# Reordering the opening of one attention, and the loads and first store of another

### What does this kernel compute?

```python
# attention A (a gated running sum), x normalised before
xc = conv1d(x, conv_w, groups=C, padding=(3, 0)) + conv_b      # 4 taps
qk = einsum('btc,ec->bte', xc, qk_w).reshape(B, T, H, D)       # 256 columns
q  = qk / maximum(sqrt(sum(qk * qk, -1)), 1e-12)
v  = einsum('btc,ec->bte', xc, v_w)
g  = sigmoid(einsum('btc,ec->bte', xc, g_w) + g_b)
state = (v * cos(t * freqs) + v * shifted(q)) * g
decay = gamma ** t
mem = cumsum(state * decay, axis=1) / (decay + 1e-06)
out = layernorm(einsum('bte,ce->btc', mem * q, o_w)) * ln_g + ln_b

# attention B (causal softmax attention), x normalised before
Q, K, V = heads(x @ Wq.T), heads(x @ Wk.T), heads(x @ Wv.T)    # 16 heads of 8
Q, K = rope(Q), rope(K)
logits = where(causal, Q @ K.T / sqrt(8), -inf)
out = (softmax(logits) @ V) @ Wo.T
```

### What was edited?

In attention A, ScalarE computes the Ln and Exp of the decay table inside the loop over chunks, at k = 1, and no longer behind the loop; its first sigmoid and square come ahead of the copy of the turned output weights. TensorE does the first gate and query, then the turning of the output weights, then the second gate, then their folding; the first query waits for six of the eight normalised chunks and not for all. VectorE's order of normalised chunks, convolutions, angles and decay tables is new. In attention B the 24 rows of a load are ordered by channel and then part, where they were ordered by part and then channel, for queries and keys alike; the first 32 channels (group 0) of the first batch are stored by transfers of their own, the loads of group 0 wait for those alone and are issued ahead of the store of the other 96 channels.

```diff
--- before.py
+++ after.py
@@ -976,7 +976,7 @@
                     if n:
                         pe.wait_ge(q_ready, 2 * (n - 1) + h + 1)
                     else:
-                        pe.wait_ge(n_out, NCH)
+                        pe.wait_ge(n_out, NCH - 2)
                     pe.matmul(qk_ps[:, h, :], Wq[:, c, :], XC[:, b, half(h)], start=True, stop=True).then_inc(qk_mm, 1)
 
             def square_sum(n):
@@ -1036,17 +1036,17 @@
                 if 0 <= k - 2:
                     norm_mean(k - 2)
             pe.wait_ge(s_w, 16 * N_W)
+            gate(0)
+            query(0)
             pe.wait_ge(n_out, NCH)
             for c in range(CT):
                 last = pe.transpose(v_ps[:, 0, c * P:(c + 1) * P], Wo[:, c, :], ident[:, :])
             last.then_inc(wo_turned, 1)
-            gate(0)
-            query(0)
+            gate(1)
             pe.wait_ge(wo_copied, 1)
             for c in range(CT):
                 last = pe.matmul(v_ps[:, 1, c * P:(c + 1) * P], WoT[:, c, :], keep["centre"][:, :], start=True, stop=True)
             last.then_inc(wo_mm, 1)
-            gate(1)
             square_sum(0)
             value(0)
             for w in WINDOWS:
@@ -1151,6 +1151,11 @@
                 if k < NCH:
                     act.wait_ge(xt, k + 1)
                     act.activation(X[:, half(k)], e_ps[:, k % 2, :], ACT.Copy).then_inc(xe, 1)
+                if k == 1:
+                    act.wait_ge(s_tab, TABLES)
+                    act.activation(rdecay[:, :, :], decay[:, :, :], ACT.Ln, bias=tiny[:, :]).then_inc(s_rln, 1)
+                    act.wait_ge(s_rln, 1)
+                    act.activation(rdecay[:, :, :], rdecay[:, :, :], ACT.Exp, scale=-1.0).then_inc(s_rexp, 1)
                 if 0 <= k - 1 < NCH:
                     norm_square(k - 1)
                 if 0 <= k - 2:
@@ -1161,15 +1166,11 @@
                     act.wait_ge(s_w, 16 * N_W)
                 if k >= 5 and k % 2:
                     first_tap((k - 5) // 2)
-            act.wait_ge(s_tab, TABLES)
-            act.activation(rdecay[:, :, :], decay[:, :, :], ACT.Ln, bias=tiny[:, :]).then_inc(s_rln, 1)
-            act.wait_ge(s_rln, 1)
-            act.activation(rdecay[:, :, :], rdecay[:, :, :], ACT.Exp, scale=-1.0).then_inc(s_rexp, 1)
+            sigmoid(0)
+            square(0)
             act.wait_ge(wo_turned, 1)
             act.activation(WoT[:, :, :], v_ps[:, 0, 0:CT * P].rearrange("p (c n) -> p c n", c=CT), ACT.Copy)\
                .then_inc(wo_copied, 1)
-            sigmoid(0)
-            square(0)
             sigmoid(1)
             first_tap(NB - 1)
             act.wait_ge(wo_mm, 1)
@@ -1282,15 +1283,18 @@
                                          op0=ALU.add, op1=ALU.add).then_inc(e_added, 1)
 
             angles(0)
-            for b in range(NB):
-                norm_out(2 * b)
-                norm_out(2 * b + 1)
-                if b == 1:
-                    angles(1)
-                    dve.wait_ge(s_w, 16 * N_W)
-                if b:
-                    convolve(b - 1)
+            for k in range(4):
+                norm_out(k)
+            dve.wait_ge(s_w, 16 * N_W)
+            convolve(0)
+            for k in range(4, 6):
+                norm_out(k)
+            convolve(1)
+            for k in range(6, 8):
+                norm_out(k)
+            angles(1)
             decays(0)
+            convolve(2)
             for w in WINDOWS:
                 if w < NU:
                     n, b, c = w, w // CT, w % CT
@@ -1385,6 +1389,8 @@
         turned, held, rotated = sem("turned"), sem("held"), sem("rotated")
         rsum, p1, r1, p2, p3 = sem("rsum"), sem("p1"), sem("r1"), sem("p2"), sem("p3")
         s_parts_out = [sem("q_out"), sem("k_out")]
+        s_first_rows = sem("first_rows")
+        FIRST_ROWS = BG * BD
         s_load = [sem(f"load{i}") for i in range(RING)]
         s_rows = [sem(f"rows{i}") for i in range(2)]
         s_back = [[sem(f"back{half}_{i}") for i in range(2)] for half in range(2)]
@@ -1476,21 +1482,31 @@
 
             def store_parts(b, w):
                 sp.wait_ge(p3, 2 * b + w + 1)
-                sp.dma_start(qk_dram[w][:, b * P:(b + 1) * P, :].rearrange("a c t -> c a t"), RP[:, w, :, :])\
+                lo = 0 if b else FIRST_ROWS
+                sp.dma_start(qk_dram[w][:, b * P + lo:(b + 1) * P, :].rearrange("a c t -> c a t"), RP[lo:P, w, :, :])\
                   .then_inc(s_parts_out[w], 16)
+
+            def store_first_rows(w):
+                sp.wait_ge(p3, w + 1)
+                sp.dma_start(qk_dram[w][:, 0:FIRST_ROWS, :].rearrange("a c t -> c a t"), RP[0:FIRST_ROWS, w, :, :])\
+                  .then_inc(s_first_rows, 16)
 
             def load(m):
                 rows = slice(m * BG * BD, (m + 1) * BG * BD)
-                sp.wait_ge(s_parts_out[0], 16 * (m // 4 + 1))
+                if m:
+                    sp.wait_ge(s_parts_out[0], 16 * (m // 4 + 1))
+                else:
+                    sp.wait_ge(s_first_rows, 16 * 2)
                 for a in range(PARTS):
                     at = slice(a * PARTS * BD, (a + 1) * PARTS * BD)
-                    q = qk_dram[0][a, rows, :].rearrange("(e g) t -> e (g t)", g=BG).unsqueeze(0)\
-                        .broadcast_to([PARTS, BD, BG * T])
+                    q = qk_dram[0][a, rows, :].rearrange("(e g) t -> e (g t)", g=BG).unsqueeze(1)\
+                        .broadcast_to([BD, PARTS, BG * T])
                     sp.dma_start(QS[at, m % RING, :, :].rearrange("p g t -> p (g t)"), q).then_inc(s_load[m % RING], 16)
-                sp.wait_ge(s_parts_out[1], 16 * (m // 4 + 1))
+                if m:
+                    sp.wait_ge(s_parts_out[1], 16 * (m // 4 + 1))
                 for a in range(PARTS):
                     at = slice(a * PARTS * BD, (a + 1) * PARTS * BD)
-                    k = qk_dram[1][:, rows, :].rearrange("c (e g) t -> c e (g t)", g=BG)
+                    k = qk_dram[1][:, rows, :].rearrange("c (e g) t -> e c (g t)", g=BG)
                     sp.dma_start(KS[at, m % RING, :, :].rearrange("p g t -> p (g t)"), k).then_inc(s_load[m % RING], 16)
 
             def store_out(n, half):
@@ -1516,8 +1532,11 @@
                   .then_inc(s_rows[m % 2], 16)
 
             for w in range(2):
+                store_first_rows(w)
+            load(0)
+            for w in range(2):
                 store_parts(0, w)
-            for m in range(RING):
+            for m in range(1, RING):
                 load(m)
             for w in range(2):
                 store_parts(1, w)
@@ -1760,6 +1779,8 @@
             def first_part(b, w):
                 act.wait_ge(rsum, 2 * b + w + 1)
                 wait(act, s_parts_out[w], 16 * b)
+                if b == 1:
+                    act.wait_ge(s_first_rows, 16 * 2)
                 act.activation(RP[:, w, 0, :], work_buffers(b, w)[0], ACT.Copy).then_inc(p1, 1)
 
             def second_part(b, w):
```

### What did one profiled run look like?

One profiled execution on the slowest core, in us unless ns is written; L12 is line 12 of the kernel. 1 busy time (PEld: TensorE's weight loads), 2 busy tenths in 40 slices (PEclk: granted clock), 3 DMA queues, 4 the chain that ended last, 5 costly groups with the idle time before them and its releaser, 6 DMA issues. The chain is left out here.

```text
span 2267.1 us, 45147 instructions
## 1 busy us (share of the span) xinstructions
PE 2085.4 (92%) x16918; PEld 1082.1 (48%) x16918; DVE 1793.4 (79%) x2386; ACT 1390.3 (61%) x3475; POOL 1166.4 (51%) x529
## 2 busy tenths in 40 slices
PE   5687899999999997799999999987899999999997
PEld 2233555555555553343333333324555555555554
DVE  6886889989899993566777777716888999899993
ACT  7555576666666664346565656665666666666753
POOL 0117778777777771135000000016877777777770
PEclk9899999999999999889999999999999999999999
DMA  2004111112111111212111111113112111111111
GB/s 61 0 1 125 32 36 43 38 34 48 34 37 45 34 34 37 93 46 72 66 50 50 41 44 52 32 29 108 34 37 45 34 43 39 34 44 42 34 34 42
DMA packets 85564, 101.16 MB, mean 45 GB/s; under 512 B 13305, under 2 KB 59329, under 8 KB 83045
## 3 DMA queue, kind: packets, MB, share of 16 engines
q1 hardware_dynamic: 82917, 96.58, 16.1%
q10 hardware_dynamic: 2432, 1.70, 0.3%
HBM read 35.98 MB, written 8.39 MB: 20 GB/s over the span
## 5 line engine op out<-in xcount | busy, mean ns | idle before, releaser
L831 POOL TENSOR_TENSOR ffn_RN<-ffn_SS,ffn_mhalf 128x16 f32<-128x16 f32 x128 | 372.5, 2910 | 282.2 <-DVE ffn_SS L777 281.7
L1930 DVE TENSOR_REDUCE attn_b_NX<-attn_b_s 128x1 f32<-128x512 f32 (+3 forms) x608 | 385.4, 660 | 144.9 <-PE attn_b_s L1632 140.5
L825 POOL TENSOR_TENSOR ffn_QK<-ffn_T 128x1024 f32<-128x1024 f32 x128 | 421.4, 3293 | 19.4 <-DVE ffn_T L725 19.2
L576 ACT ACTIVATE ffn_PB<-ffn_s,ffn_NM 128x128 f32<-128x128 f32 x1024 | 359.9, 385 | 102.2 <-DVE ffn_NM L747 102.2
L1841 ACT ACTIVATE attn_b_PT<-attn_b_s 128x1024 f32<-128x1024 f32 (+3 forms) x352 | 298.3, 870 | 200.5 <-PE attn_b_s L1663 196.0
L612 ACT ACTIVATE ffn_SQ<-ffn_w 128x1024 f32<-128x1024 f32 x128 | 131.0, 1024 | 312.4 <-DVE ffn_T L725 312.1
L819 POOL TENSOR_TENSOR ffn_PB<-ffn_PB,ffn_RDEN 128x1024 f32<-128x1024 f32 x128 | 243.6, 1903 | 23.6 <-DVE ffn_RDEN L710 23.6
L367 PE MATMUL ffn_w<-ffn_Wqkv,ffn_H 128*128 128x512 f32 x512 | 245.2, 602 | 9.9 <-ACT ffn_SQ L612 5.6
L576 ACT ACTIVATION_READ_ACCUMULATOR ffn_PB<-ffn_s,ffn_NM 128x1 f32 x1024 | 230.9, 226 | 0.0
L1632 PE MATMUL attn_b_s<-attn_b_KS,attn_b_QS 72*128 72x512 bf16 (+3 forms) x768 | 220.2, 335 | 4.8 <-DVE attn_b_NX L1930 1.4
L741 DVE TENSOR_TENSOR ffn_QK<-ffn_QK,ffn_RN 128x1024 f32<-128x1024 f32 x128 | 221.5, 1730 | 0.4 <-POOL ffn_RN L831 0.3
(11 more groups left out here) (256 smaller groups left out, 3760.9 us busy)
## 6 DMA issues: line engine op xcount, KB each, us to landing
ffn_Voff<-ffn_Vcur SPq DMA_DIRECT2D x248, 128.0 KB, 2.3
attn_b_QS<-attn_b_qk_parts SPq DMA_DIRECT2D x48, 192.0 KB
attn_b_KS<-attn_b_qk_parts SPq DMA_DIRECT2D x48, 192.0 KB
ffn_H<-ffn_Y SPq DMA_DIRECT2D x64, 128.0 KB, 2.5
ffn_H<-ffn_U SPq DMA_DIRECT2D x64, 128.0 KB, 2.5
attn_b_qk_parts<-attn_b_RP SPq DMA_DIRECT2D x8, 768.0 KB, 10.2
ffn_rope<-in_ffn_rope_dram SPq DMA_DIRECT2D x4, 1024.0 KB, 8.0
attn_b_rope<-attn_b_OS SPq DMA_DIRECT2D x252, 16.0 KB
```

The lines of the kernel that those rows point to most:

```text
L576: last = act.activation(PB[:, x % 2, e, p, :], s_ps[:, e, p * P:(p + 1) * P], ACT.Exp, bias=NM[:, x % 2, e, p:p + 1], accum_out=DEN[:, x % ...
L825: pool.tensor_tensor(QK[:, x % 2, :, :, :].rearrange("p c q k -> p (c q k)"), T1[:, :, :, :].rearrange("p c h k -> p (c h k)"), T2[:, :, : ...
L831: pool.tensor_tensor(RN[:, x % 2, :], SS[:, x % 2, :], mhalf[:, :], ALU.pow).then_inc(rnorm, 1)
L1930: dve.tensor_reduce(NX[:, m % 2, c, g:g + pack, i], s1_ps[k % 2][:, 0:pack * (hi - lo)].rearrange("p (q w) -> p q w", q=pack), AX_X, ALU.m ...
```

### What were the times without the change?

| what | value |
|---|---|
| time, median of 3 | 2264.09 us (2260.16 to 2266.58) |
| the profiled execution's own time | 2268.87 us |
| its span | 2267.1 us |
| PE (TensorE matmul) busy | 2085.4 us, 92% |
| DVE (VectorE) busy | 1793.4 us, 79% |
| ACT (ScalarE) busy | 1390.3 us, 61% |
| POOL (GpSimd) busy | 1166.4 us, 51% |
| mean granted TensorE clock | 0.97 of full |
| DMA moved | 101.16 MB, mean 45 GB/s |

### Did it help?

The edit hardly moved the run time (-0.48%).

The kernel takes 2257.21 us (median of 20 executions, 2252.45 to 2260.25) where the kernel before takes 2268.80 us (20 executions, 2260.16 to 2273.18). The ratio is 0.9952, 95% interval 0.9944 to 0.9959: 10.9 us faster, between 9.3 and 12.7. 2257.21 us lies just above the upper end of its range, 2257.

The account below looks back on a forecast made before the run. VectorE, nearly full, was to bound the first attention after its opening, and TensorE the second after its load wait. Sum: 2264.1 - 5.9 - 10.5 = 2247.7 us; predicted 2248 us, range 2243 to 2257.

Parts of the forecast that it names:

- The loads run on as many DMA engines as their outermost extent has: Second attention's loads: outermost extent eight instead of three gives eight engines, about 1 us per 192 KB load instead of 2.6.
- The rival that issue becomes slower: Second attention: more descriptors slow issue, split store lands late, TensorE waits 10 us longer; about 2268 us; no separate chance.
- The whole wait of 10.70 us goes: Second attention: last load lands near 934 to 935, ahead of TensorE at 936.2, removing its wait; counted as 10.5 us.
- The small store, of the first group's 32 channels apart from the rest, lets the loads start 2 us earlier: Second attention: the small store lands some 2 us earlier than 929.1, where the loads were issued from.
- The opening gives 5.9 us: First attention's opening: first query starts at about 57.8 instead of 63.72; VectorE nearly full afterwards, so 5.9 us stay.
- the prediction's three terms (3.9, 1.2 and some 2 us): Opening, ScalarE: table's Ln and Exp 3.9, third first tap's wait 1.2, output weights' turning and folding some 2 us.
- The 1.2 us: Opening, ScalarE: the third first tap no longer waits behind the second convolution, another 1.2 us.
- the 3.9 us of the table's Ln and Exp: Opening: both fit ScalarE's 4.65 us idle time before its first square, so 3.9 us leave its path to the first inverse norm.
- VectorE then sets the start, at about 57.8: Opening: VectorE's own work, done by 56.65 before, costs about 1 us more waiting in the new order; first query about 57.8.
- The start of the sum: Time of the kernel before, from which the forecast gains were subtracted: 2264.1 us.

### Why was the prediction right in direction and wrong in size?

Forecast were 16.4 us of gain, 5.9 in the first attention's opening and 10.5 in the second attention, and a time of 2247.7 us (2243 to 2257). Measured are 10.9 us (9.3 to 12.7), ratio 0.9952. The main cause is the order of the rows in the second attention's loads. That alone made the kernel 7.0 us faster (4.3 to 9.8) and its stage, from attention B's first product to its last addition, 6.9 us shorter (615.0 instead of 621.9 us). The rest is the opening: alone it made the kernel 4.3 us faster (1.8 to 7.0).

**The loads run on as many DMA engines as their outermost extent has.** Right. The share of the sixteen was 0.19 with an extent of three and is 0.50 with eight, at 74 to 80 and 167 GB/s, in windows with only loads under way. In the Trainium skill, DMA: Bandwidth & Descriptors, "Why a DMA increments its semaphore by 16 and not by 1", the number of engines of such a copy is the largest up to 16 that divides the slowest dimension of both sides; with 24 rows in the destination and 3 or 8 in the source that makes 3 and 8, and the trace agrees (0.19 and 0.50). The rival that issue becomes slower didn't come: three loads are issued in 2.20 us, where it was 2.32.

**The whole wait of 10.70 us goes.** This step failed. The term was put at 10.5 us and measured 6.8 (stage of 615.1 instead of 621.9 us; 5.7 us, 3.6 to 7.5, for the kernel with this part alone). Two things were left out of it:

- The wait had a second condition behind the loads. TensorE also needs the last normalised chunk, and VectorE ended that at 938.29 before, where the prediction had TensorE ready at 936.2. After the change TensorE still stands 2.17 us, and starts 0.06 us after that chunk.
- The 10.70 us were read from one execution, and some 1.8 us of them were its own. Its loads were issued 28.3 us into the stage, and in five other profiles with the store as it was 26.3 us; with the old loads four of them show TensorE standing 8.9 to 9.2 us. That late start cost its stage nothing, as 621.9 us are what four others with the old loads take too: the granted clock was at 0.50 (1.2 GHz) from 939 to 952 us, 8 of these 13 us passed while TensorE stood, and its second value product then ran at full clock in 2.02 us. Where the scores begin earlier that product mostly runs at 0.50: 3.65 to 3.75 us in four of the five others with the old loads, 3.71 after the change.

So either way of counting gives the 6.8 us: 8.5 us earlier at the first scores than in that execution, less 1.7 for the slower product; or the 8.9 to 9.2 us of standing in the others, less the 2.17 that stay. The low clock is a cost in both kernels that the change leaves in place. With two products whose result nobody reads filling the 2.17 us the clock stayed at 1.00, both value products took 2 us, and the stage fell by another 3.4 us to 611.7 (one profile).

**The small store, of the first group's 32 channels apart from the rest, lets the loads start 2 us earlier.** It did not, and it is worth nothing. The loads were issued 26.2 to 26.3 us into the stage in three profiles with it, and 26.3 in five without it; only in the one that the prediction was made from was it 28.3. With the old order of rows it left the scores at 44.30 us, in the range without it (44.24 to 44.68), and the stage at 621.9; timed, the kernel was no faster (1.0013, 1.0002 to 1.0023). With the rows reordered it isn't needed either: without it the scores began 37.55 us into the stage, with it 37.56.

**The opening gives 5.9 us.** About right, 4.6 us by the end of attention A, and so is the account of it as a whole: ScalarE's path becomes shorter than VectorE's, and VectorE then sets the start. The first query starts 5.4 us earlier in the mean of two profiles against four. ScalarE's first inverse norm ends at 53.87 instead of 63.69 us, 9.8 us earlier, where the prediction's three terms (3.9, 1.2 and some 2 us) make 7.1. (The 1.2 us were a wait for a chunk that stood behind VectorE's first convolution, not its second.) What doesn't hold is that the 3.9 us of the table's Ln and Exp leave that path by themselves. With that move alone the kernel took 1.0004 times the time of before (0.9993 to 1.0015): ScalarE then stood 4.60 us for the turned output weights, which TensorE made only after VectorE's last normalised chunk. The new order without the table's move brought the first query 3.7 us forward; the table's move adds 1.7 on top of it. So the larger share is the new order, of which TensorE's and ScalarE's part is enough: the first gate and query no longer stand behind that turning. With VectorE's old order kept the query started at 57.47 us, 0.8 us earlier still.

**VectorE then sets the start, at about 57.8.** Right in kind, 0.6 us early. It starts at 58.40 without a wait; its third convolution took 6.01 us, where the others take 3.92, beside a multiplication on GpSimd from 51.45 to 54.76. In all four profiles with VectorE's new order the two overlap and it takes 6.0 us; with the old order the multiplication comes later and it takes 3.9. So the new order, put at 1 us, costs VectorE 2.5: with the old one kept its own work was done at 55.86, and not at 58.40. In the Trainium skill, GPSIMD Engine Reference, "1. Specifications", GpSimd shares its interfaces to the memory with VectorE and contends with instructions that read two inputs there; the convolution does, and the trace agrees with 6.01 against 3.92.

**The start of the sum.** It was three executions with a median of 2264.09 us; twenty gave 2268.80. So the time of 2257.2 us lies 9.5 us over the 2247.7 forecast: 4.8 us from the gain (16.4 against 11.6 between the two medians) and 4.7 from the start.

### What carries over to other kernels?

A wait named after its last releaser is worth only the time to the next condition behind it: look for what else the waiting instruction needs and when that came, before the whole wait is written into a sum. Read it in more than one execution too, as 1.8 of 10.7 us were here one execution's own. The same holds for an engine's freed time: follow what its next instruction waits for on the other engines, as 3.9 us off ScalarE were worth nothing until the order in front of it changed. Look at the outermost extent of each transfer on both sides, as an order of rows that changes nothing in the result can put it on eight engines instead of three.

### What did the runs show of the hardware?

- A stand of TensorE of 2.17 us was followed by 10 us at 0.50 of its clock, though it was busy for 8.94 of those 10. Filling it with work of no use cost 0.5 us at the first scores, kept the clock at 1.00 and brought 3.4 us net.
- The stretch of low clock can swallow a later or an earlier start: with the first scores 46.08 or 44.24 to 44.50 us into the stage it takes the same 621.9 us, in five profiles. It isn't fixed to the code either: in a sixth, with the scores at 44.68, the second value product was back at full clock (2.02 us) and the stage took 617.0 us.
- Loads of 192 KB ran at 74 to 80 GB/s at a DMA share of 0.19, three of sixteen engines, and at 167 GB/s at 0.50, eight; the store of all 128 rows ran at a share of 1.0 and 374 GB/s (925 to 928 us before).
- Three convolution instructions of VectorE with two inputs each took 6.0 us beside a GpSimd multiplication of 3.31 us, and 3.9 us without one.
